# Dividing a causal convolution differently between TensorE and VectorE, with GpSimd building more diagonal weights

### What is the reference?

```python
x = x + _L0_xattn_ref(ctx, ctx, _layernorm(x), Wk, Wv, bv, Wq, bq, Wo, bo)

def _L0_attn_ref(input_data, W1, W2, bias, embeddings_table):      # the mixer
    et = embeddings_table.at[0].set(0.0)                            # 21 taps x 512 channels
    x_c = jnp.transpose(input_data, (0, 2, 1))
    w = jnp.transpose(et)[:, None, ::-1]
    h_hatt = conv_general_dilated(x_c, w, padding=[(20, 0)], feature_group_count=512)
    return input_data @ W1 + transpose(h_hatt) @ W2 + bias

x = x + _L0_attn_ref(_layernorm(x), W1, W2, bias, table)
x = x + _L0_ffn_ref(_layernorm(x), ...)                             # routed and shared experts
```

### What does the change do?

TensorE takes 49 of the 80 pairs (chunks 3 and 2 whole, taps 12 to 20 of chunk 1), VectorE 31 (chunk 0 whole, taps 1 to 11 of chunk 1). The 14 diagonal pairs beyond the first 35 have no room of their own; GpSimd builds them in the place of the attention probabilities `ph` and `pl` after the last transposes of these have landed, and ahead of `xpl` in its order. The piece of weights with index 2 goes from VectorE to GpSimd and piece 3 from GpSimd to VectorE, after its taps. VectorE no longer waits for ScalarE's copy of chunks 2 and 3 before its first tap. The W2 products come in the order of chunks 3, 2, 0, 1.

```diff
-SPLIT_TAP = 6
-PE_TAPS = [(3, j) for j in range(1, TAPS)] + [(2, j) for j in range(SPLIT_TAP, TAPS)]
+SPLIT_TAP = 12
+PE_TAPS = [(c, j) for c in (3, 2) for j in range(1, TAPS)] + [(1, j) for j in range(SPLIT_TAP, TAPS)]
+EARLY = 35
...
+        late_h = ph[:].rearrange("p b k -> p (b k)").rearrange("p (n k) -> p n k", k=P)
+        late_l = pl[:].rearrange("p b k -> p (b k)").rearrange("p (n k) -> p n k", k=P)
+
+        def diagonal(n):
+
+            return (diagh[:, n], diagl[:, n]) if n < EARLY else (late_h[:, n - EARLY], late_l[:, n - EARLY])
...
             for n, (c, j) in enumerate(PE_TAPS):
+                if n == EARLY:
+                    for b in range(TB):
+                        pool.wait_ge(s_pT[b], 32 * NG)
...
-            pool.wait_ge(s_whi, 4)
-            pool.wait_ge(s_wlo, 3)
-            nc.gpsimd.tensor_scalar(landing[3], landing[3], WSC, None, ALU.mult).then_inc(s_scaled, 1)
+            pool.wait_ge(s_whi, 3)
+            pool.wait_ge(s_wlo, 2)
+            nc.gpsimd.tensor_scalar(landing[2], landing[2], WSC, None, ALU.mult).then_inc(s_scaled, 1)
...
-            for n, c in enumerate((0, 1, 3)):
+            for n, c in enumerate((3, 2, 0)):
...
-            split_lo(0, 0, 2)
             dve.wait_ge(s_res, TB)
...
-            dve.wait_ge(s_x3, 1)
...
-            order_dve = [(c, j) for j in range(1, TAPS) for c in (0, 1)]
-            order_dve += [(2, j) for j in range(1, TAPS) if (2, j) not in PE_TAPS]
+            order_dve = [(c, j) for j in range(1, TAPS) for c in (1, 0) if (c, j) not in PE_TAPS]
...
-            dve.wait_ge(s_pe, 16)
-            dve.wait_ge(s_zero, step_of[2])
-            V.scalar_tensor_tensor(t1[:, 2], ps[:, 7, 0:TOK], 1.0 / WSC, t1[:, 2], ALU.mult, ALU.add)\
+            dve.wait_ge(s_wlo, 3)
+            split_lo(0, 0, 3)
+            dve.wait_ge(s_pe, 17)
+            dve.wait_ge(s_zero, step_of[1])
+            V.scalar_tensor_tensor(t1[:, 1], ps[:, 0, 0:TOK], 1.0 / WSC, t1[:, 1], ALU.mult, ALU.add)\
...
-            pe.wait_ge(s_diag, 3 * len(PE_TAPS))
+            pe.wait_ge(s_diag, 3 * EARLY)
             pe.wait_ge(s_zero, 1)
             for n, (c, j) in enumerate(PE_TAPS):
+                if n == EARLY:
+                    pe.wait_ge(s_diag, 3 * len(PE_TAPS))
...
-            for b, c in ((0, 0), (0, 1), (0, 3), (1, 0), (1, 1)):
+            for b, c in ((0, 3), (1, 3), (0, 2), (1, 2), (0, 0)):
                 chunk(b, c)
-            chunk(0, 2).then_inc(s_pe, 1)
-            chunk(1, 3)
-            chunk(1, 2).then_inc(s_pe, 1)
+            chunk(0, 1).then_inc(s_pe, 1)
+            chunk(1, 0)
+            chunk(1, 1).then_inc(s_pe, 1)
```

More of the change, by code:

```diff
@@ L159, in perceiver_kernel @@
         dtap = sb("dtap", [P, P], F32, att)
-        diagh = sb("diagh", [P, len(PE_TAPS), P], F16, att)
-        diagl = sb("diagl", [P, len(PE_TAPS), P], F16, att)
+        diagh = sb("diagh", [P, EARLY, P], F16, att)
+        diagl = sb("diagl", [P, EARLY, P], F16, att)
         ph = sb("ph", [P, TB, GK], F16, att)
@@ L312, in perceiver_kernel @@
         tok_view = lambda a: a.rearrange("o (b p) d -> p (o b) d", p=P)
-        H_DONE = 1 + 2 * (TAPS - 1) + SPLIT_TAP
+        H_DONE = 1 + (TAPS - 1) + (SPLIT_TAP - 1) + 1
         block = keep.enter_context(nc.Block())
@@ L437, in _ @@
             for n, (c, j) in enumerate(PE_TAPS):
+                if n == EARLY:
+                    for b in range(TB):
+                        pool.wait_ge(s_pT[b], 32 * NG)
                 if n > 0:
                     pool.wait_ge(s_diag, 3 * n)
+                hi, lo = diagonal(n)
                 nc.gpsimd.tensor_scalar(dtap[:], ident[:], table_sb[:, c, j:j + 1], WSC, ALU.mult, ALU.mult)\
@@ L442, in _ @@
                 pool.wait_ge(s_diag, 3 * n + 1)
-                nc.gpsimd.tensor_copy(diagh[:, n], dtap[:]).then_inc(s_diag, 1)
+                nc.gpsimd.tensor_copy(hi, dtap[:]).then_inc(s_diag, 1)
                 pool.wait_ge(s_diag, 3 * n + 2)
-                nc.gpsimd.tensor_tensor(diagl[:, n], dtap[:], diagh[:, n], ALU.subtract).then_inc(s_diag, 1)
+                nc.gpsimd.tensor_tensor(lo, dtap[:], hi, ALU.subtract).then_inc(s_diag, 1)
             for h in (1, 0):
@@ L453, in _ @@
                 nc.gpsimd.tensor_tensor(x1[:, b], x1[:, b], bias_b[:], ALU.add).then_inc(s_res, 1)
-            pool.wait_ge(s_whi, 4)
-            pool.wait_ge(s_wlo, 3)
-            nc.gpsimd.tensor_scalar(landing[3], landing[3], WSC, None, ALU.mult).then_inc(s_scaled, 1)
+            pool.wait_ge(s_whi, 3)
+            pool.wait_ge(s_wlo, 2)
+            nc.gpsimd.tensor_scalar(landing[2], landing[2], WSC, None, ALU.mult).then_inc(s_scaled, 1)
             pool.wait_ge(s_scaled, 1)
-            nc.gpsimd.tensor_tensor(wl[:, 0, 3], landing[3], wh[:, 0, 3], ALU.subtract).then_inc(s_wlo, 1)
-            for n, c in enumerate((0, 1, 3)):
+            nc.gpsimd.tensor_tensor(wl[:, 0, 2], landing[2], wh[:, 0, 2], ALU.subtract).then_inc(s_wlo, 1)
+            for n, c in enumerate((3, 2, 0)):
                 pool.wait_ge(s_hth, n + 1)
@@ L575, in _ @@
             nc.scalar.activation(xph[:, 0:2, TAPS - 1:], xpad[:, 0:2, TAPS - 1:], ACT.Copy).then_inc(s_xph, 1)
-            for c in (0, 1):
-                act.wait_ge(s_zero, 1 + 2 * (TAPS - 2) + c + 1)
+            for n, c in enumerate((3, 2)):
+                act.wait_ge(s_pe, 15 + n)
+                nc.scalar.activation(t1[:, c], ps[:, 6 + n, 0:TOK], ACT.Copy, scale=1.0 / WSC).then_inc(s_x3, 1)
+                act.wait_ge(s_x3, 2 + n)
                 nc.scalar.activation(t1h[:, c], t1[:, c], ACT.Copy).then_inc(s_hth, 1)
[L579 to L582, removed]
+            act.wait_ge(s_zero, H_DONE - 1)
+            nc.scalar.activation(t1h[:, 0], t1[:, 0], ACT.Copy).then_inc(s_hth, 1)
             act.wait_ge(s_zero, H_DONE)
-            nc.scalar.activation(t1h[:, 2], t1[:, 2], ACT.Copy).then_inc(s_hth, 1)
+            nc.scalar.activation(t1h[:, 1], t1[:, 1], ACT.Copy).then_inc(s_hth, 1)
             root(4)
@@ L587, in _ @@
             for h in range(2):
-                act.wait_ge(s_pe, 19 + h)
+                act.wait_ge(s_pe, 20 + h)
                 nc.scalar.activation(xTh[:, 2 * h:2 * h + 2], cols(6)[:, 2 * h:2 * h + 2], ACT.Copy).then_inc(s_xh, 1)
@@ L876, in _ @@
                 step_of[c] = n + 2
-            dve.wait_ge(s_pe, 16)
-            dve.wait_ge(s_zero, step_of[2])
-            V.scalar_tensor_tensor(t1[:, 2], ps[:, 7, 0:TOK], 1.0 / WSC, t1[:, 2], ALU.mult, ALU.add)\
+            dve.wait_ge(s_wlo, 3)
[3 more added lines that the diff above has]
+            V.scalar_tensor_tensor(t1[:, 1], ps[:, 0, 0:TOK], 1.0 / WSC, t1[:, 1], ALU.mult, ALU.add)\
                 .then_inc(s_zero, 1)
             dve.wait_ge(s_hth, 4)
-            V.tensor_tensor(t1l[:, 2], t1[:, 2], t1h[:, 2], ALU.subtract).then_inc(s_ht2, 1)
+            V.tensor_tensor(t1l[:, 1], t1[:, 1], t1h[:, 1], ALU.subtract).then_inc(s_ht2, 1)
             dve.wait_ge(s_res, 2 * TB)
             def mixed(b):
-                dve.wait_ge(s_pe, 17 + b)
+                dve.wait_ge(s_pe, 18 + b)
                 return V.scalar_tensor_tensor(macc[:, b], ps[:, 2 + b, :], 1.0 / WSC, x1[:, b], ALU.mult, ALU.add)
@@ L900, in route_top @@
             def route_top():
-                dve.wait_ge(s_pe, 21)
+                dve.wait_ge(s_pe, 22)
                 for b in range(TB):
@@ L1209, in _ @@
                     mm(ps[:, 2 + b, :], rows((xph, xpl), c, b, TAPS - 1)[1], of(2, c)[0], start=False, stop=False)
-            pe.wait_ge(s_diag, 3 * len(PE_TAPS))
+            pe.wait_ge(s_diag, 3 * EARLY)
             pe.wait_ge(s_zero, 1)
             for n, (c, j) in enumerate(PE_TAPS):
+                if n == EARLY:
+                    pe.wait_ge(s_diag, 3 * len(PE_TAPS))
                 final = n + 1 == len(PE_TAPS) or PE_TAPS[n + 1][0] != c
-                last = parts(ps[:, 6 if c == 3 else 7, 0:TOK], (diagh[:, n], diagl[:, n]),
+                last = parts(ps[:, {3: 6, 2: 7, 1: 0}[c], 0:TOK], diagonal(n),
                              [t[:, c, TAPS - 1 - j:TAPS - 1 - j + TOK] for t in (xph, xpl)],
@@ L1219, in chunk @@
             def chunk(b, c):
[L1220 to L1226, removed]
+                if c == 1:
                     pe.wait_ge(s_hth, 4)
                     pe.wait_ge(s_ht2, 1)
-                return parts(ps[:, 2 + b, :], rows((t1h, t1l), c, b), of(3, c), False, c == 2)
-            for b, c in ((0, 0), (0, 1), (0, 3), (1, 0), (1, 1)):
+                else:
+                    n = (3, 2, 0).index(c) + 1
+                    pe.wait_ge(s_hth, n)
+                    pe.wait_ge(s_htl, n)
+                return parts(ps[:, 2 + b, :], rows((t1h, t1l), c, b), of(3, c), False, c == 1)
+            for b, c in ((0, 3), (1, 3), (0, 2), (1, 2), (0, 0)):
                 chunk(b, c)
-            chunk(0, 2).then_inc(s_pe, 1)
-            chunk(1, 3)
-            chunk(1, 2).then_inc(s_pe, 1)
+            chunk(0, 1).then_inc(s_pe, 1)
```

(2 more changed lines are left out.)

### What did one profiled run look like?

One profiled execution on the slowest core, in us unless ns is written; L12 is line 12 of the kernel. 1 busy time (PEld: TensorE's weight loads), 2 busy tenths in 40 slices (PEclk: granted clock), 3 DMA queues, 4 the chain that ended last, 5 costly groups with the idle time before them and its releaser, 6 DMA issues.

```text
span 856.6 us, 12569 instructions
## 1 busy us (share of the span) xinstructions
PE 825.9 (96%) x4622; PEld 458.1 (53%) x4622; DVE 679.8 (79%) x996; ACT 490.0 (57%) x666; POOL 101.4 (12%) x128
## 2 busy tenths in 40 slices
PE   8999999999999999999999999895999999999997
PEld 7544444444444444444444444562777777755553
DVE  2988888788887888878878785798888667689993
ACT  2865665665656666566565562502755456578771
POOL 3998800000000000000000000071000000000000
PEclk9999999999999999999999999997999999999999
DMA  8898889788997888988888844402767456478930
GB/s 319 292 286 278 268 297 281 255 258 251 293 279 237 244 274 284 247 230 234 259 281 266 241 138 70 187 1 74 319 240 270 173 204 236 164 266 336 342 132 25
DMA packets 123702, 199.81 MB, mean 233 GB/s; under 512 B 106768, under 2 KB 106768, under 8 KB 108560
## 3 DMA queue, kind: packets, MB, share of 16 engines
q1 hardware_dynamic: 123664, 199.32, 72.0%
HBM read 173.08 MB, written 0.52 MB: 203 GB/s over the span
## 4 chain that ended last, share of the span: by engine, by line
PE 78%; DVE 12%; ACT 5%; issue 2%; DMA 1%; DVEq 0%; SPq 0%; POOL 0%; ACTq 0%
PE ps L1123 25%; PE ps L1093 25%; PE ps L1259 11%; PE ps L1275 6%; PE ps L1350 5%; PE ps L1367 3%; DVE t L874 3%; DVE cTl L717 2%; PE ps L1082 2%; DVE wl L826 1%; ACT prob L491 1%; DVE cNl L722 1%; DVE cm L728 1%; DMA wts<-wmats_dram 1%; ACT wh L555 1%
## 5 line engine op out<-in xcount | busy, mean ns | idle before, releaser
L826 DVE SCALAR_TENSOR_TENSOR wl<-wraw,wh 128x2048 f16<-128x2048 f32 (+1 forms) x63 | 134.9, 2154 | 26.9 <-ACT wh L555 26.8
L1123 PE MATMUL ps<-cNh,pTh 128*128 128x512 f16 x392 | 148.6, 379 | 0.1
L1123 PE MATMUL ps<-cNl,pTh 128*128 128x512 f16 x392 | 148.6, 379 | 0.0
L1123 PE MATMUL ps<-cNh,pTl 128*128 128x512 f16 x392 | 148.6, 379 | 0.0
L722 DVE TENSOR_TENSOR cNl<-rawN,cNh 128x1024 f16<-128x1024 f32 x112 | 122.0, 1090 | 0.1
L717 DVE TENSOR_TENSOR cTl<-rawT,cTh 128x896 f16<-128x896 f32 x112 | 118.5, 1101 | 4.2 <-ACT cTh L472 4.1
L485 ACT ACTIVATE alpha<-dm 128x1 f32<-128x1 f32 x56 | 11.4, 204 | 191.8 <-DVE dm L734 191.8
L555 ACT ACTIVATE wh<-wraw 128x2048 f16<-128x2048 f32 x60 | 113.3, 1904 | 11.9 <-PE ps L1123 10.0
L739 DVE TENSOR_TENSOR pl<-prob,ph 128x896 f16<-128x896 f32 x56 | 61.2, 1093 | 72.4 <-ACT prob L491 72.4
L476 ACT ACTIVATE cNh<-rawN 128x1024 f16<-128x1024 f32 x112 | 99.8, 943 | 0.9 <-PE ps L1123 0.9
L472 ACT ACTIVATE cTh<-rawT 128x896 f16<-128x896 f32 x112 | 99.8, 945 | 0.6 <-DMA rawT<-ctx_t_dram 0.6
(11 more groups left out here) (206 smaller groups left out, 1183.4 us busy)
## 6 DMA issues: line engine op xcount, KB each, us to landing
wraw<-wexp_dram SPq DMA_DIRECT2D x60, 1024.0 KB, 5.2
rawT<-ctx_t_dram SPq DMA_DIRECT2D x28, 1792.0 KB, 7.6
rawN<-ctx_nat_dram SPq DMA_DIRECT2D x28, 1792.0 KB, 11.6
land<-wmats_dram SPq DMA_DIRECT2D x8, 512.0 KB, 12.5
wts<-wmats_dram SPq DMA_DIRECT2D x2, 1024.0 KB, 8.9
pTh<-ph SPq DMA_TRANSPOSE x56, 3.3
pTl<-pl SPq DMA_TRANSPOSE x56, 3.4
rawN<-x_dram SPq DMA_DIRECT2D x2, 256.0 KB, 2.9
```

The source lines that it names most:

```text
L826: last = V.scalar_tensor_tensor(wl[:, par, k, a:b], landing[k][:, a:b], WSC, wh[:, par, k, a:b], ALU.mult, ALU.subtract)
L1123: last = mm(psO[:, b, :], p[:, t, b * P:(b + 1) * P], k[:, par, t], start=(t == 0 and p is pTh and k is cNh), stop=(t == KT - 1 and p is pTl))
```

### How long did it take before?

| what | value |
|---|---|
| time, median of 3 | 858.69 us |
| the profiled execution's own time | 858.3 us |
| span of its profile | 856.6 us |
| busy: PE, DVE, ACT, POOL | 825.9, 679.8, 490.0, 101.4 us |
| PE busy in 580 to 586 us | 0.00 of 6.00 us, granted clock 0.50 |
| DVE busy in 580 to 586 us | 6.00 of 6.00 us |
| PE idle before the W2 products (L1150), released by POOL t1l L461 | 9.6 us |
| POOL, mean of L440, L443, L445 over 35 pairs in attention | 1047, 502, 731 ns |
| one VectorE step late in the convolution (4 of L874 in 2.92 us) | 0.73 us |
| one piece of low weights on DVE (L826, 128x2048) | 2.29 us |

### What happened to the run time?

New time over old: 0.9955, so close to no change.

The changed kernel takes 855.48 us (median of 16 runs, 853.52 to 857.80) where the kernel before takes 859.15 us (median of 16 runs beside it): a ratio of 0.9955, 95% interval 0.9946 to 0.9963, or 3.7 us. The profiled execution has a span of 853.6 us. The forecast was 851.0 us, 7.7 us less: the direction holds, the gain is half of it.

A forecast was written before the change was run, and what follows sets the result against it. The prediction took VectorE's taps to bound the kernel where the change acts. The norm before the W2 products' consumer starts 7.7 us earlier, at 584.6 instead of 592.32: 858.7 less 7.7 makes 851.0 us, range 849.3 to 854.2.

The forecast's parts named there:

- the price of a VectorE step: VectorE's taps: 0.67 us a step, so twenty-two alternating steps take 14.7 us; with nine dependent ones they end at 578.9.
- VectorE's taps hold the chain to about 589 us: Kernel before: VectorE's taps bound it from about 559 to 589 us and release the W2 products; 14 steps go.
- the nine steps that each need the one before: End of VectorE's taps: nine dependent steps at 0.73 us take 6.6 us.
- The earlier start: Ahead of VectorE's taps: about 1.0 us goes with the moved weight piece, 0.7 us with the dropped wait; start near 557.6.
- TensorE be the limit from 580.6 on: TensorE's 147 matmuls run from 564.5 to 580.6, six W2 chunks of 0.65 us follow; the norm can start at 584.6.
- The late diagonals: GpSimd's pairs after the last transpose, by 534.83: 19 to 22 us, done by 557, before `xpl` is due at 558.2.
- The strongest way to a slower kernel: Pairs of about 2.5 us hold GpSimd until 570, `xpl` comes at 572.5, 861 us results; chance of slower 0.05.
- What lies behind the first residual add: Everything behind the norm's start, the next weight loads too, hangs on these events and moves with them.

### Why was the prediction right in direction and wrong in size?

The main cause of the measured outcome: VectorE's taps of the convolution stayed the limit, because a large part of their time was not their own. GpSimd's work on `xpl` (the low part of the mixer's input), the bias and one weight piece holds them, and this part stayed whole when 14 of 45 taps left. The holds ended at 574.73 us into the kernel before and at 574.62 us into the changed one. In the changed kernel 14 taps had begun by then, 16.8 us after the first; undisturbed they need 14 x 0.395 = 5.5 us, so about 11 of the 25.4 us of taps were held time. Without GpSimd's weight piece the same taps took 7.7 us less and the kernel 850.3 us, about what was forecast.

The 3.7 us that were won (859.15 to 855.48 us) come together as follows. TensorE's last W2 products wait for chunk 0, whose taps ended at 583.4 us in place of 585.5. Of these 2.1 us, a weight piece newly put behind the taps took 1.5 back, because GpSimd's low part of chunk 0 ran beside it and took 2.20 us in place of 0.67; TensorE took up the waiting products at 586.24 in place of 586.84. The larger part was won on TensorE: before, all 18 products ahead of the first residual add came after this wait, 5.5 us; after, chunks 3 and 2 had been multiplied in time that was idle before, and six products were left, 2.8 us. So the first residual add came at 589.00 in place of 592.32 us.

- The step that failed was the price of a VectorE step. The prediction divided a run of 37 steps that took 24.77 us into 0.67 us each, and let the rest of the taps shrink in that proportion; 22 steps that alternate between two chunks were to take 14.7 us and took 20.9 (557.85 to 578.72), and the taps were to end at 578.9 and ended at 583.3. The first residual add came as much later than forecast (589.00 for 584.6); that the 5.7 us from the taps to it came out as forecast was luck, since another path filled them (the weight piece, below). The steps were not alike: undisturbed ones took 0.395 us, and single ones beside GpSimd's two long instructions 3.85 and 4.3 us. The mean hid a fixed cost. The 29 multiply-adds that stayed took 24.78 us again. With GpSimd's weight piece replaced by a write of zeros, the same 29 took 17.11 us, the stretch from the end of attention to the residual add was 5.3 us shorter, and the kernel took 850.3 us. With the same replacement in the kernel before, its stretch was 7.9 us shorter and it took 850.0 us: the holds stood there too.
- The Trainium skill says why it is this pair of engines ("SBUF — State Buffer", section "Who interferes with whom"): a VectorE instruction with two inputs in SBUF contends with a GpSimd instruction that reads SBUF, and not with one that only writes it. This case agrees on both sides: each tap reads the input and the running sum, steps beside reading instructions took up to 4.3 us, and steps beside GpSimd's 1.80 us write kept their 0.40 us.
- The prediction let VectorE's taps hold the chain to about 589 us and took 14 steps off it. In the trace the chain left VectorE at 585.5, after chunk 0; the last five of the 45 taps, those of chunk 2, were not on it, because TensorE's products ran without a break from 586.84 and came to chunk 2 after it was ready. So nine steps left the chain, not 14. The sum itself was built from a new timeline and did not use this.
- The prediction priced the nine steps that each need the one before at 0.73 us, from four such steps that ran beside GpSimd's low parts; they took 0.52 us, 4.6 us in place of 6.6. This error of 2.0 us went the other way. Giving eight taps back to VectorE cost about 1.2 us in the stretch and 1.7 us by the ratios, where the prediction's prices ask for 4.9 us.
- The earlier start was counted as 1.7 us. The taps did start 1.4 us earlier (557.85 in place of 559.22), but ran into GpSimd's holds, which start with `xpl` at 559.00 in place of 559.27; at the end of the holds 14 taps had begun in place of 12, which is 0.8 us.
- The prediction let TensorE be the limit from 580.6 on, with the weight piece behind VectorE's taps hidden beside it. TensorE's own sum was right (taps done at 579.5, no break in them), but VectorE came later, so the piece lay on the path: beside it GpSimd's low part of chunk 0 grew from 0.7 to 2.20 us, and TensorE, idle from 582.3 to 586.2, resumed at 0.43 us a W2 product and a granted clock of 0.53, near the lower of its two levels (1.2 of 2.4 GHz). With that piece moved behind the last merge the stretch shrank by 2.0 us and TensorE, idle for 2.4 us, resumed at 0.21 us a product.
- The late diagonals (the 14 pairs built in the place of `ph` and `pl`) were sized at 19 to 22 us, done by 557, and took 24.1 us, mostly because two of their instructions were held for 2.25 and 2.35 us by VectorE's weight pieces, which the prediction had not counted as disturbing. They ended at 559.04 and so held up `xpl`, whose input was ready at 558.42, by about 0.4 us. The strongest way to a slower kernel, pairs of 2.5 us each that hold up `xpl` until 572, did not come: they took 1.72 us each.
- What lies behind the first residual add moved with it, as foreseen: 264.6 us against 264.3 us.

What is shown by runs is the hold of GpSimd's weight piece, its size in both kernels, and the part of VectorE's moved piece. The holds beside `xpl` and the bias addition (four steps of 1.4 to 1.5 us in the changed kernel) were read from the rows only; that work was not taken away.

### What carries over to other kernels?

Before pricing a step by the mean of a run of equal instructions, look at them one by one: a run of 37 whose mean is 0.67 us can be 32 of 0.4 us, two of about 4 us and three of 1.4 us, and removing steps then wins only the small ones. If a neighbour's instruction causes the large ones, taking that instruction away can be worth more than dividing the work anew (here 8.4 us against 3.7; no run shows what it costs to put it elsewhere). And work put behind a chain that is thought not to be the limit should be placed where it costs nothing if the chain turns out to be the limit.

### What did the runs show of the hardware that was not expected?

One VectorE step is held by one reading GpSimd instruction for most of its length (3.85 us beside a row of 5.53 us, 4.28 beside 4.37); five steps ran between the two holds, most of them while the record of the first GpSimd instruction still ran (to 569.95 us). The other way round, a dense stream of alternating VectorE steps can keep GpSimd out until it ends: with eight taps given back, a GpSimd subtraction stood for 7.24 us, from 578.02 to the end of the alternating steps, where the same subtraction took 0.67 us beside steps that each need the one before (in the changed kernel without GpSimd's weight piece) and 0.71 us at the end of the alternating steps (in the changed kernel).
